# Attention block: VectorE makes the low part of z ahead of the next tile's row maxima

**Profiler page.** The page is one execution under the profiler, slowest core; times in us unless marked ns, Lnnn a source line. Parts: engine busy times, 40 slices in busy tenths (PEclk is TensorE's granted clock), DMA queues, the critical chain, the costliest instruction groups (busy, mean ns, idle before and its releaser), DMA issues.

```text
span 2354.5 us, 49313 instructions
## 1 busy us (share of the span) xinstructions
PE 2174.0 (92%) x14352; PEld 1953.1 (83%) x14352; DVE 1863.7 (79%) x4728; ACT 1711.1 (73%) x3651; POOL 1671.8 (71%) x1849
## 2 busy tenths in 40 slices
PE   4999999998899999998989999999898999999978
PEld 3888888887789888887768888888787888888877
DVE  6898989875788888887478888888757878888874
ACT  2887878784488788888358788788745878788863
POOL 2888888772588888886268788787626878788842
PEclk8999999999999999999999999999999999999989
DMA  5133323331222222222122222222213222222221
GB/s 194 48 93 94 92 85 92 106 91 41 64 75 75 63 74 71 75 75 90 41 70 69 71 71 74 75 70 66 90 37 93 75 55 71 66 75 70 75 86 36
DMA packets 78573, 178.68 MB, mean 76 GB/s; under 512 B 11360, under 2 KB 29408, under 8 KB 73952
## 3 DMA queue, kind: packets, MB, share of 16 engines
q1 hardware_dynamic: 78304, 175.33, 25.7%
HBM read 87.21 MB, written 20.97 MB: 46 GB/s over the span
## 4 chain that ended last, share of the span: by engine, by line
PE 54%; issue 20%; DVE 11%; POOL 8%; ACT 6%; DMA 1%; DVEq 0%; SPq 0%; ACTq 0%; POOLq 0%
PE zp L432 18%; PE mb L432 17%; PE sc L432 12%; PE tp L491 7%; ACT sg L662 4%; POOL v_sb L1154 3%; DVE e_sb L867 2%; DVE part L832 2%; POOL sg L1085 2%; DVE raw L830 2%; POOL e_sb L1104 1%; DVE zt L785 1%; POOL qk L1097 1%; POOL swp L1092 1%; ACT e_sb L668 1%
## 5 line engine op out<-in xcount | busy, mean ns | idle before, releaser
L1104 POOL TENSOR_TENSOR e_sb<-e_sb,sg 128x128 f32<-128x128 f32 (+7 forms) x512 | 688.9, 1345 | 169.9 <-ACT e_sb L668 169.9
L432 PE MATMUL sc<-qk 128*128 128x512 f32 (+2 forms) x2304 | 557.5, 369 | 28.9 <-DVE neg_max L873 17.3
L432 PE MATMUL zp<-wt,v_sb 128*128 128x256 f32 x3840 | 513.5, 287 | 17.8 <-DVE acc L888 17.6
L432 PEld LDWEIGHTS zp<-wt,v_sb 128*128 128x128 f32 x3840 | 496.0, 195 | 32.5 <-issue 17.8
L867 DVE CUSTOM_DVE_ANT_0 e_sb<-sc,sg 128x128 f32<-128x128 f32 (+7 forms) x512 | 384.7, 751 | 138.0 <-POOL sg L1085 137.0
L785 DVE TENSOR_TENSOR wt<-tp,wt 128x512 fp32r<-128x512 f32 (+3 forms) x768 | 400.9, 550 | 57.3 <-ACT wt L645 51.8
L432 PEld LDWEIGHTS sc<-qk 128*128 128x128 f32 x2304 | 379.7, 191 | 78.4 <-DVE neg_max L873 17.9
L668 ACT ACTIVATE e_sb<-e_sb,neg_max 128x128 f32<-128x128 f32 (+7 forms) x512 | 397.2, 776 | 32.4 <-DVE neg_max L873 32.4
L662 ACT ACTIVATE sg<-sc 128x128 bf16<-128x128 f32 (+7 forms) x512 | 334.0, 652 | 104.3 <-PE sc L432 103.9
L645 ACT ACTIVATE wt<-tp 128x512 fp32r<-128x512 f32 (+3 forms) x768 | 346.8, 488 | 85.0 <-PE tp L491 79.2
L1092 POOL TENSOR_TENSOR swp<-swp,part 128x512 f32<-128x512 f32 x256 | 332.4, 1299 | 73.7 <-DMA swp<-raw 72.8
(11 more groups left out here) (76 smaller groups left out, 2707.9 us busy)
## 6 DMA issues: line engine op xcount, KB each, us to landing
swp<-raw SPq DMA_DIRECT2D x512, 128.0 KB, 2.3
wqkv<-wqkv_kept SPq DMA_DIRECT2D x26, 1536.0 KB, 6.6
wo<-wo_kept SPq DMA_DIRECT2D x26, 512.0 KB, 3.2
wqkv_kept<-wqkv SPq DMA_DIRECT2D x8, 1536.0 KB, 5.4
w_stage<-w_attn SPq DMA_DIRECT2D x32, 256.0 KB, 2.6
e_sb<-x SPq DMA_DIRECT2D x5, 1024.0 KB, 5.7
bias_sb<-biases SPq DMA_DIRECT2D x34, 130.0 KB, 2.2
wo_kept<-wo SPq DMA_DIRECT2D x8, 512.0 KB, 7.0
```

The lines of the kernel that those rows point to most:

```text
L432: last = nc.tensor.matmul(dst, stat[a], mov[c], start=start and n == 0, stop=stop and n == 2, skip_group_check=not check)
L1104: nc.gpsimd.tensor_tensor(e, e, sg_tile(tile), ALU.mult).then_inc(w_ready, 1)
```

**Timings so far.**

- time, median of 3 (lowest to highest): 2355.01 us (2354.49 to 2356.29)
- profiled execution: time, span: 2356.45 us, 2354.5 us
- mean granted TensorE clock: 0.979
- busy PE, PEld (weight load): 2174.0 us (92%), 1953.1 us (83%)
- busy VectorE, ScalarE, GpSimd: 1863.7 us (79%), 1711.1 us (73%), 1671.8 us (71%)
- chain of waits that ended last: PE 54%, issue 20%, VectorE 11%, GpSimd 8%, ScalarE 6%

**Computes.**

```python
scores = jnp.where(causal, einsum(q, k) / ATTN_SCALE, 0)
max_v = jnp.max(jnp.abs(scores), axis=-1, keepdims=True)
sgn = jnp.sign(scores)
attn_w = sgn * jnp.exp(sgn * scores - max_v)
attn = attn_w / (jnp.sum(jnp.abs(attn_w), axis=-1, keepdims=True) + 1e-06)
z = jnp.einsum('bkhd,bhqk->bqhd', v, attn)
out = jnp.einsum('bqhd,hdm->bqm', z, W_O) + b_O
```

**Patch.** In an even slot VectorE now issues `z_low` first, and the maxima of tile s+1 and, where there is one, the low part of v behind it. No instruction is added or taken away, and none changes its operands or its waits.

```diff
                 projected_out = s % 2 == 0 and s >= 4 and not (last and s - 4 >= SLOTS)
+                if projected_out:
+                    z_low((s - 4) // 2, it)
                 if not (last and s + 1 >= SLOTS):
                     maxima(s + 1, it)
                 vp = vp_at(s - 2, last)
                 if vp:
                     n, pair, unit = vp
                     v_low(it * ITER_VP + n, pair % 2, unit)
-                if projected_out:
-                    z_low((s - 4) // 2, it)
                 pj = pj_at(s - 1, last)
```

**Estimate beforehand.** TensorE, busy 92% of the span, was taken to set the pace. 0.57 - 0.14 = 0.43 us a head, 27 us for 64 heads, gave 2328 us, put at 2330 for delays that do not fit; range 2312 to 2352 us.

**After the run.** Run time stayed within half a per cent, down by 0.28%.

The changed kernel takes 2349.23 us (median of 7 runs, 2347.78 to 2351.86) against 2356.29 us before (7 runs, 2354.49 to 2358.49): the ratio is 0.9972, 95% interval 0.9962 to 0.9981. It is faster by some 7 us; 25 us were forecast.

What follows compares the result with a forecast made beforehand.

Steps and rivals of the forecast that it cites:

- The output projection waits for z's low part: TensorE's idle gap before the output projection: 52.9 us in 73 waits, about once in each of the 64 heads.
- Pair 0: Head's first pair: 0.85 us of maxima leaves the path to z's low part, so TensorE's whole 0.57 us idle goes.
- pair 1: Head's second pair: VectorE idles some 0.14 us more before the maxima, moving the next head's projection by that.
- The delay of pair 2: VectorE held 0.83 us, expected to fit because TensorE still has transposes and scores to do first.
- that of pair 3: Head's last pair: VectorE idles before z's low part anyway; no cost was put in the sum.
- The strongest counter-case named: Pair 2's 0.83 us reaches TensorE in every head: 0.40 us lost a head, 2381 us; chance of slower 0.11.
- 27 us for 64 heads: Whole kernel: the net gain of 0.43 us a head taken for all 64 heads, giving 2328 us.
- The change removes no work: Even slots: only the order of two VectorE steps turns, so each of a head's four pairs was looked at separately.

**Why the prediction was wrong in size.**

The measured outcome is a gain of about 23 us in the heads without weight splitting, less a loss of about 16 us in batch 0, where VectorE also splits the fetched weights into high and low parts. The main cause of the loss is that VectorE and GpSimd hold each other up, and the new order makes VectorE reach most of these splits early in a long GpSimd instruction, where the old order had it there late in one or in a short one: the 24 splits grow from 30.3 to 50.4 us, and batch 0's stretch of 15 heads from 462.3 to 479.2 us. It was shown by replacing the splits' low parts by an instruction of the same size with one SBUF input (it writes zeros, so that kernel leaves these low parts out): the time fell from 2349.2 to 2336.8 us and that stretch to 463.4 us, while the same replacement in the old order changed nothing that the runs resolve (ratio 1.0009, interval 0.9996 to 1.0022).

That the kernel became faster was forecast, for the reason that the trace shows. That 2349.2 us lies inside the stated range of 2312 to 2352 us is luck: no term of the sum allowed for instructions that take longer.

- **The output projection waits for z's low part, about once a head, and that wait goes.** Right: 52.9 us fell to 9.0.
- **Pair 0 gains 0.57 us, pair 1 costs 0.14, the sum is 0.43 us a head.** Right wherever no weights are split: batch 1's stretch became 6.5 us shorter in 15 heads, 0.43 us each, and batches 2 and 3 some 0.5 to 0.6 us. With the new order for pair 0 alone, batches 2 and 3 gained a further 0.17 and 0.12 us a head and batch 1 nothing, at a lower granted clock; that fits a cost of pair 1 of this size, but stretches in the same order differ by as much as 0.11 us a head between kernels. Of the 0.14 us, only 0.10 lie between the two times read for pair 1; the other 0.04 have no row.
- **The delay of pair 2, and that of pair 3, fit.** Right in the heads without splitting: the new order for pair 0 alone was better there than for all four pairs by no more than 0.17 us a head, little over the cost reckoned for pair 1. The strongest counter-case named, pair 2's 0.83 us landing on TensorE in every head for 2381 us, did not come.
- **27 us for 64 heads.** This is the step that failed: the heads of batch 0 lost 16.9 us in the stretch where they were to gain 6.5. One head of batch 1 was read and its sum was multiplied by all heads. The heads of batch 0 are not of that kind: the profile's row of 32 loads of `w_stage` and the kernel's `split` argument tell that VectorE has 24 more pairs of instructions there. Put back to the old order in that part alone, the kernel took 2334.0 us, close to the 2330 us forecast for the change.
- **The change removes no work, and none was taken to be added.** This is why the multiplication failed. The instructions are the same, but their durations are not fixed: VectorE's busy time rose from 404.1 to 421.4 us in batch 0's stretch. The trace of before held the warning: the low parts of W_O took 1025 ns and those of the other chunks 714 ns for the same 128 x 512, so some were already held up.

What remains of the loss is only argued: with the one-input low parts batch 0 still misses the gain of some 6 us of its heads, and the copies making the high parts, 19.8 us there against 11.3 before, are the likely cause; no run took that growth away by itself.

**What to carry to other kernels.**

Before a gain read from one repetition is multiplied, list the repetitions that hold other instructions of the engine concerned, and read one of each kind. An order that leaves the work alike can still change durations: where the same shape of instruction shows two durations in a trace, look at what the other engine runs at that time, and count such instructions as able to grow when they move. A reordering can be kept to the stage where it pays; here that was worth 15 us more than the change everywhere.

**What the runs showed of the hardware.**

A VectorE subtraction of two SBUF operands, 128 x 512, took 0.68 us with no GpSimd instruction running at its start and 1.79 us when it began 0.05 us behind a GpSimd addition of 1.29 us; a one-input form with a sum, begun 0.05 us behind the same addition, took 0.67 us. Of 36 such subtractions that began while a GpSimd instruction ran, in the kernels before and after, 35 ended 0.54 to 0.56 us behind its end, however long it took. A VectorE copy of 128 x 512 from SBUF to SBUF was held up as well, from 0.42 to as much as 1.65 us on average with the new order for pair 0 alone; the 18 copies of the changed kernel that began while GpSimd ran ended 0.28 to 0.29 us behind it. The hold-up goes both ways: GpSimd's mask took 0.67 us behind the subtraction and 0.42 us alone.
